# Loading the last 32 weight rows three times over, and which token lies on which partition

### What does this kernel compute?

```python
mod = jax.nn.swish(c) @ w_mod + b_mod
sh_msa, sc_msa, g_msa, sh_mlp, sc_mlp, g_mlp = jnp.split(mod, 6, axis=1)
xn = _ln(x) * (1 + sc_msa[:, None, :]) + sh_msa[:, None, :]
qkv = xn @ w_qkv + b_qkv            # 288 x 864, 16 heads of 18
q, k, v = (qkv[0], qkv[1], qkv[2])  # after a reshape to heads
q = _ln(q, g_q)
k = _ln(k, g_k)
attn = jax.nn.softmax(jnp.einsum('bhqd,bhkd->bhqk', q, k) * HD ** (-0.5), axis=-1)
o = jnp.einsum('bhqk,bhkd->bhqd', attn, v)
o = o.transpose(0, 2, 1, 3).reshape(B, N, H) @ w_proj + b_proj
x = x + g_msa[:, None, :] * o
xn2 = _ln(x) * (1 + sc_mlp[:, None, :]) + sh_mlp[:, None, :]
h = jax.nn.gelu(xn2 @ w1 + b1, approximate=True)   # 1152 columns
x = x + g_mlp[:, None, :] * (h @ w2 + b2)
```

### What does the change do?

The three copies of a weight's last 32 rows come in three transfers from the same rows, where one transfer with a repeat count of 3 brought them; the waits count the two further transfers. And partition p holds the tokens 2p and 2p+1, in x as it is loaded and in the output as it is stored, where it held p and 128+p.

```diff
-        x_t = x.rearrange("b (t p) n -> b p t n", p=P)
-        out_t = out.rearrange("b (t p) n -> b t p n", p=P)
+        x_t = x.rearrange("b (p t) n -> b p t n", t=TT)
+        out_t = out.rearrange("b (p t) n -> b t p n", t=TT)
...
-                def last_rows(w):
-                    return w[None, 2 * P:HID].broadcast_to([3, REST, w.shape[1]])
+                def load_last_rows(dst, w, sem):
+                    for r in range(3):
+                        sp.dma_start(dst[r * REST:(r + 1) * REST, :], w[2 * P:HID, :]).then_inc(sem, 16)
...
-                sp.dma_start(wq_raw_c[0:CB, :], last_rows(w_qkv)).then_inc(wqc_in, 16)
+                load_last_rows(wq_raw_c, w_qkv, wqc_in)
...
-                sp.dma_start(wp_raw_c[0:CB, :], last_rows(w_proj)).then_inc(wp_in, 16)
-                sp.dma_start(w1_raw_c[:, :], last_rows(w1)).then_inc(w1_in, 16)
+                load_last_rows(wp_raw_c, w_proj, wp_in)
+                load_last_rows(w1_raw_c, w1, w1_in)
...
-                act.wait_ge(wp_in, 48)
+                act.wait_ge(wp_in, 80)
...
-                act.wait_ge(w1_in, 32)
+                act.wait_ge(w1_in, 64)
...
-                dve.wait_ge(wqc_in, 32)
+                dve.wait_ge(wqc_in, 64)
```

### What does the profiler show before the change?

How to read it: one execution, slowest core, us unless ns; L and a number is a source line. 1 busy time by engine, 2 the same in 40 slices (tenths; PEclk the granted TensorE clock), 3 DMA queues, 4 the chain that set the end, 5 groups by cost and what they waited for, 6 DMA issues and landing times.

```text
span 144.6 us, 3109 instructions; the slowest of 8 cores (139.8 to 144.6 us)
## 1 busy us (share of the span) xinstructions
PE 121.3 (84%) x1004; PEld 97.7 (68%) x1004; DVE 83.3 (58%) x195; ACT 73.7 (51%) x125; POOL 50.0 (35%) x67
## 2 busy tenths in 40 slices
PE   3906992499779999999789499999889999999990
PEld 3805891389578996657534147545878999989990
DVE  2137039996888668896879865365443665050013
ACT  2100007502924999375679445957947248435530
POOL 3008004921040710599999300001016063443420
PEclk9985699757968999999999879999999999999998
DMA  2799995121069340000000000000000000020002
GB/s 19 120 231 233 174 173 136 72 79 68 0 204 373 129 161 0 7 0 2 0 7 0 0 2 6 1 5 0 0 2 2 5 0 0 5 82 0 0 0 82
DMA packets 5445, 8.59 MB, mean 59 GB/s; under 512 B 1032, under 2 KB 3892, under 8 KB 5431
## 3 DMA queue, kind: packets, MB, share of 16 engines
q1 hardware_dynamic: 4989, 8.38, 22.6%
q10 hardware_dynamic: 442, 0.03, 0.3%
HBM read 7.79 MB, written 0.59 MB: 58 GB/s over the span
## 4 chain that ended last, share of the span: by engine, by line
PE 63%; DMA 12%; DVE 8%; ACT 5%; issue 5%; SPq 3%; DVEq 1%; ACTq 0%
DMA wq_raw<-in_L_cond_w_qkv 12%; PE ps_a L408 5%; PE ps_c L283 4%; PE ps_a L283 4%; PE ps_a L462 3%; PE ps_d L462 3%; PE ps_a L361 2%; DVE max_parts L980 2%; PE ps_b L532 2%; DVE neg_max L965 2%; PE ps_d L532 2%; PE ps_d L539 2%; PE ps_b L533 2%; PE ps_d L510 2%; PE ps_b L539 2%
## 5 line engine op out<-in xcount | busy, mean ns | idle before, releaser
L965 DVE TENSOR_REDUCE neg_max<-ps_a 128x2 f32<-128x512 f32 x32 | 21.4, 687 | 6.0 <-PE ps_a L408 5.2
L1150 POOL TENSOR_TENSOR g_lo<-squares,g_hi 128x256 fp32r<-128x256 f32 x17 | 12.8, 756 | 21.5 <-ACT g_hi L749 21.1
L283 PE MATMUL ps_b<-ident 128*128 128x128 f32 x100 | 15.5, 315 | 2.4 <-POOL ident L1160 2.4
L283 PEld LDWEIGHTS ps_b<-ident 128*128 128x128 f32 x100 | 14.3, 225 | 3.3 <-issue 3.2
L1127 POOL TENSOR_TENSOR rstd<-var_eps,neg_half 128x2 f32<-128x2 f32 x4 | 2.8, 692 | 33.5 <-DVE var_eps L858 33.5
L408 PE MATMUL ps_a<-kT,qT 54*128 54x256 f16 x64 | 11.8, 282 | 2.4 <-DVE neg_max L965 2.2
L1153 POOL TENSOR_TENSOR w_lo<-w_raw,w_hi 128x864 fp32r<-128x864 f32 (+1 forms) x5 | 11.3, 2283 | 0.4 <-POOL wp_c L1204 0.2
L725 ACT ACTIVATE probs<-ps_c,score_scale 128x1024 f32<-128x1024 f32 x8 | 8.9, 1112 | 2.9 <-PE ps_c L448 2.9
L725 ACT ACTIVATE probs<-ps_b,score_scale 128x1024 f32<-128x1024 f32 x8 | 8.9, 1112 | 2.2 <-PE ps_b L448 2.1
L408 PEld LDWEIGHTS ps_a<-kT,qT 54*128 54x128 f16 x64 | 3.9, 96 | 8.6 <-issue 6.7
L356 PE MATMUL ps_a<-wq_hi,t_hi 128*128 128x432 f32 x8 | 3.3, 557 | 6.6 <-ACT wq_hi L769 4.9
(11 more groups left out here) (242 smaller groups left out, 342.1 us busy)
## 6 DMA issues: line engine op xcount, KB each, us to landing
wm<-in_L_cond_w_mod SPq DMA_DIRECT2D x1, 1296.0 KB, 20.8
w_raw<-in_L_cond_w SPq DMA_DIRECT2D x1, 1296.0 KB, 10.6
w_raw<-in_L_cond_w SPq DMA_DIRECT2D x1, 1152.0 KB
wq_raw<-in_L_cond_w_qkv SPq DMA_DIRECT2D x3, 288.0 KB, 18.1
wm<-in_L_cond_w_mod SPq DMA_DIRECT2D x1, 648.0 KB
res<-in_x SPq DMA_DIRECT2D x2, 288.0 KB, 12.9
gates<-gates_scratch SPq DMA_DIRECT2D x2, 288.0 KB, 3.5
out_x<-gated SPq DMA_DIRECT2D x4, 144.0 KB, 1.8
```

What stands on the lines that cost most here:

```text
L283: pe.matmul(dst[:, 0:P], ident[:, :], ident[:, :], start=True, stop=True)
L965: dve.tensor_reduce(neg_max[s][:, quad // 2, qt, parity, j:j + 2], ps_a[:, BANK * parity:BANK * (parity + 1)].rearrange("p (j n) -> p j n" ...
L1150: pool.tensor_tensor(g_lo[s][:, m, :], g_full[:, n % G_BUFS, :], g_hi[s][:, m, :].bitcast(F32), ALU.subtract).then_inc(g_lo_kept, 1)
```

### What were the times without the change?

| | before |
|---|---|
| time of three runs, median (lowest to highest) | 146.41 us (145.86 to 147.08) |
| profiled execution: span of the slowest core | 144.6 us |
| profiled execution: spans of the eight cores | 139.8 to 144.6 us |
| busy: PE, VectorE, ScalarE, GpSimd | 84%, 58%, 51%, 35% |
| chain that ended last: PE, DMA, VectorE, ScalarE | 63%, 12%, 8%, 5% |

### What did the forecast say?

The prediction took the first 27 us as bound by waiting for weights, with the repeats on three DMA engines. 146.4 - 4.5 = 141.9 us, less about half a microsecond, gave 141.4 us, range 138.4 to 145.2 us.

### What happened to the run time?

Faster: a run takes 4.3% less time than it did.

| | before | after |
|---|---|---|
| median of four runs (lowest to highest) | 146.18 us (145.86 to 147.08) | 139.80 us (138.66 to 140.89) |
| ratio, 95% interval | | 0.957 (0.949 to 0.965) |
| profiled execution: span of the slowest core | 144.6 us | 139.3 us |
| profiled execution: spans of the eight cores | 139.8 to 144.6 us | 134.6 to 139.3 us |
| chain that ended last: PE, DMA, VectorE | 63%, 12%, 8% | 69%, 8%, 9% |

The kernel is 4.3% faster. Medians are of all executions and ratios leave out the slow ones (one die's cores longer at a lower clock, or a time over 1.5% above the kernel's fastest), of which the profiled execution of the changed kernel, 140.89 us, is one. Its slowest core is core 5 again, so the rows of both kernels are of the same core.

What follows compares the result with a forecast made beforehand.

Steps and rivals of the forecast that it cites:

- The main cause: First 27 us, waiting for weights: each broadcast, outer count 3, is carried by three of sixteen DMA engines; everything issued behind waits.
- The landings: Start of the kernel: with three transfers of 32 rows, the repeats and w_qkv land near 15 to 17 us.
- 4.5 us from weights that land earlier: VectorE's multiplication at 21.71 us, then held by the transposes, starts at about 17.2 us; the chain behind shifts 4.5 us.
- Half a microsecond from a TensorE that idles less: Before TensorE's first product: less idling brings about half a microsecond more, from 141.9 to 141.4 us.
- The issues and the token order: Two further issues cost at most twice 0.94 us of SyncE, in a full queue; x's larger pieces; nothing counted for either.
- The other side, a memory that sets the rate: Rival for the landings: memory's rate holds them, w_qkv comes two issues later, near 148.0 us; slower by over 1% got 0.05.

### Why was the prediction right, and where its terms were off?

The prediction was 141.4 us, faster by 5.0 us; measured were 139.80 us, 6.4 us less than 146.18, inside its range. The cause of the gain is that the last 32 rows of w_qkv no longer sit on three of the sixteen DMA engines, ahead of the rest of w_qkv: the last of it landed at 16.6 instead of 22.1 us, as the mean over the eight cores of the profiled executions.

**The main cause: right.** The prediction read the old transfer, a repeat count of 3 outermost, as one that three DMA engines carry, so that every load behind it waits for those three. In the trace of the kernel before, thirteen engines had delivered the first w_qkv tile by 13.4 us and the other three at 20.5 to 21.4 us, and the repeats of w1 show three arrivals; after the change fifteen engines had delivered the tile by 13.6 us and the last by 15.8 us. With the three transfers in place of one repeated transfer, and the tokens as before, the kernel took 141.28 us (ratio 0.966); with that for w_qkv alone 141.32 us (0.972); with the new token order alone 145.74 us (0.997, 0.991 to 1.004). The counterproof: with the same bytes of w_qkv cut into 31 rows and 1 row, without a repeat, one engine was late by 11 us, w_qkv landed at 28.3 us in the mean of the cores, and the kernel took 151.22 us, 4.1% more than before the change.

**The landings: near.** Repeats and w_qkv were put near 15 to 17 us. The repeats came at 13.2 and w_qkv at 16.6 us in the mean of the cores, at 14.7 and 19.7 us on the slowest, whose rows the prediction had read.

**4.5 us from weights that land earlier: mis-sized, 3.2 us on the profiled core.** The step took the next thing that VectorE's multiplication needs, the transposes of x, as ending at 17.13 us, where they ended before. They ended at 18.47 us, because they follow the modulation product in TensorE's order, and that started at 13.55 us instead of 12.28 us, when its weight w_mod had landed. The multiplication started at 18.65 us and not 17.2, and the first qkv product with the low part of x at 26.12 us instead of 29.35. The wait that was to hold next had itself moved on this core. In the mean of the cores w_mod landed only 0.2 us later (11.7 instead of 11.5), but there was less to gain: the multiplication moved from 19.5 to 16.9 us and the first low-part product from 26.7 to 24.4, 2.3 us. The slowest core, from which the step was sized, had got the repeats 2.2 us later than the mean.

**Half a microsecond from a TensorE that idles less: mis-sized.** On the profiled cores the stretch from the first low-part product to the end of the last qkv product fell from 18.96 to 15.77 us, with the granted clock at 1.00, its upper level of 2.4 GHz, instead of a mean of 0.79; in the mean of the cores it fell from 18.27 to 16.15 us, 2.1 us, with 0.98 instead of 0.86. From there to the end the profiled core took 97.4 us (139.3 - 41.89) instead of 96.3 (144.6 - 48.31), but the mean is 96.5 us in both kernels, so the change took nothing back there. How much of the shorter stretch is due to the clock stays open. With 34 filler matmuls instead of 24 ahead of the products, the kernel before took 146.18 us (1.005, 0.996 to 1.014), but its stretch shrank by only 1.0 us in the mean. With 4 instead of 24 the changed kernel's stretch grew by 0.9 us in the mean.

That the sum came near is luck: the first term was too large and the second too small. Predicted were 4.5 + 0.5 = 5.0 us. The spans of the slowest core give 3.2 + 3.2 - 1.1 = 5.3 us, their means 2.3 and 2.1 us, and the device times differ by 6.4 us.

**The issues and the token order: small, as said.** The three issues of w_qkv's repeats took 2.98 us where one took 0.94 and the prediction allowed 2.82, and the w_qkv loads were issued 1.9 us later (5.93 us instead of 4.01); they landed sooner all the same. With the token order alone w_mod landed sooner (10.1 instead of 11.5 us in the mean), but the repeats still held VectorE. A share of about 1% can't be excluded.

**The other side, a memory that sets the rate: not so.** With the repeats on all engines the four slices from 7 us on moved 192 to 267 GB/s instead of 173 to 233. The memory had more to give: later the same page shows 362 GB/s. (The time named for this case was 148.0 us; 146.4 us and two issues of 0.94 us make 148.3.)

### What carries over to other kernels?

Look at the busy share of the DMA engines beside the rate: here 0.1 to 0.2 busy at some 70 GB/s meant that three of sixteen engines carried what was left, and a transfer with a small outermost count is the suspect. Such a transfer delays the loads issued behind it as well as itself (here w_qkv by 5.5 us and its own rows by 5.1, in the mean), so it matters where it stands in the queue: ahead of w_qkv it cost some 3 to 4% of the kernel, and at the queue's end no cost could be told. When you size the gain from removing a wait, take the next wait's time with a margin, and look at more cores than the slowest: here the next wait ended 1.3 us later than read, and the mean core gained 2.3 us where the slowest core's rows promised 4.5.

### What did the runs show of the hardware that was not expected?

A load issued earlier may not be untouched by what is issued behind it. The first part of w_mod, issued right ahead of the repeats, landed at 9.5 us in the mean where one engine carried the w_qkv repeats, at 10.1 to 11.9 us where three did, and at 11.7 to 12.4 us where all sixteen did, over the kernels of the table. That fits engines that work on several transfers at once, but the last two ranges overlap, no run tested it by itself, and in the first of these the later loads were also issued later.

With the repeats spread, one engine of core 5 still trails: fifteen deliver the first w_qkv tile by 13.6 us, the last at 15.8 us. Why is not known.

Filler matmuls ahead of a wait did not buy time: with 44 or 34 instead of 24 the kernel before kept its time (ratios of 1.000 and 1.005). In the profiled executions the products behind had a granted clock of 0.95 and 0.92 instead of 0.86 in the mean, and their stretch was 1.8 and 1.0 us shorter, but it began 1.6 and 0.6 us later.
